# A Mamba-2 layer on one core: each head's diagonal product issued as two products of 64 rows of q

### Which function is being tuned?

```python
Acs = jnp.cumsum(Ac, axis=-1)
tri = jnp.tril(jnp.ones((q, q), bool))
Ldec = jnp.where(tri, jnp.exp(Acs[..., :, None] - Acs[..., None, :]), 0.0)
Y_diag = jnp.einsum('bcqhn,bcshn,bhcqs,bcshp->bcqhp', Cc, Bc, Ldec, Xc)
...
Y_off = jnp.einsum('bcqhn,bchpn,bhcq->bcqhp', Cc, prev, jnp.exp(Acs))
return (Y_diag + Y_off).reshape(b, l, h, p)
```

### What does the change do?

The product of each head goes out as two. The first takes the first 64 columns of `em` as weights and writes partitions 0 to 63 of `y_ps`, the second the last 64 columns and partitions 64 to 127. The moving tile, `xdt` of the head, is the same in both. The result and its place are the same, and so are the waits and the one increment at the end.

```diff
                 for h in range(HEADS):
-                    last = pe.matmul(y_ps[:, 0, h * HD:(h + 1) * HD], em[:, k % 2, h, :],
-                                     xdt[:, k % 2, h * HD:(h + 1) * HD], start=True, stop=True)
+                    for q in (0, P // 2):
+                        last = pe.matmul(y_ps[q:q + P // 2, 0, h * HD:(h + 1) * HD], em[:, k % 2, h, q:q + P // 2],
+                                         xdt[:, k % 2, h * HD:(h + 1) * HD], start=True, stop=True)
                 last.then_inc(sem["ydiag_done"], 1)
```

### What did one profiled run look like?

The page is one execution under the profiler, slowest core; times in us unless marked ns, Lnnn a source line. Parts: engine busy times, 40 slices in busy tenths (PEclk is TensorE's granted clock), DMA queues, the critical chain, the costliest instruction groups (busy, mean ns, idle before and its releaser), DMA issues. The chain is left out here.

```text
span 2853.2 us, 63037 instructions
## 1 busy us (share of the span) xinstructions
PE 2744.5 (96%) x17155; PEld 1771.9 (62%) x17155; DVE 2645.1 (93%) x4561; ACT 2484.3 (87%) x4904; POOL 2586.3 (91%) x2474
## 2 busy tenths in 40 slices
PE   2699999999999999999999999999999999999997
PEld 1356666666666666666666666666666666666665
DVE  5799999999999999999999999999999999999984
ACT  2698998998998999998998899998998898998874
POOL 3799999999999999999999999999999999999973
PEclk8899999999999999999999999999999999999998
DMA  1010110110110110110110110110111111111000
GB/s 54 24 39 25 47 47 25 47 48 25 47 46 26 47 47 25 47 48 25 47 47 25 48 47 25 47 47 26 47 47 37 35 47 36 36 47 38 19 32 31
DMA packets 78721, 110.19 MB, mean 39 GB/s; under 512 B 28912, under 2 KB 28912, under 8 KB 78192
## 3 DMA queue, kind: packets, MB, share of 16 engines
q1 hardware_dynamic: 78320, 105.63, 11.1%
HBM read 68.86 MB, written 33.55 MB: 36 GB/s over the span
## 5 line engine op out<-in xcount | busy, mean ns | idle before, releaser
L1156 POOL TENSOR_TENSOR acc<-acc,pr 128x504 f32<-128x504 f32 (+4 forms) x1104 | 1228.0, 1115 | 85.3 <-ACT pr L717 54.9
L970 DVE SCALAR_TENSOR_TENSOR acc<-u_ps,cw_sb,acc 128x504 f32<-128x504 f32 (+5 forms) x1656 | 1137.3, 693 | 21.1 <-issue 6.7
L717 ACT ACTIVATE pr<-a_ps,cw_sb 128x504 f32<-128x504 f32 (+2 forms) x1024 | 647.1, 674 | 47.9 <-POOL acc L1156 46.5
L469 PEld LDWEIGHTS y_ps<-xdt,em 128*128 128x128 f32 x4096 | 484.1, 192 | 66.4 <-issue 52.0
L469 PE MATMUL y_ps<-xdt,em 128*128 128x64 f32 x4096 | 503.2, 276 | 2.6 <-DVE yb L904 2.6
L405 PE MATMUL m_ps<-ynt,wo_sb 128*128 128x512 f16 x1536 | 354.5, 381 | 4.6 <-ACT rstd L571 2.3
L895 DVE SCALAR_TENSOR_TENSOR em<-d_ps,gm_btok 128x512 f32<-128x512 f32 x512 | 347.7, 679 | 11.7 <-ACT d_ps L625 11.3
L1078 POOL TENSOR_TENSOR yb<-yb,z 128x512 f32<-128x512 f32 x256 | 326.0, 1274 | 25.4 <-DVE yb L912 25.4
L1078 POOL TENSOR_TENSOR yb<-yb,dx 128x512 f32<-128x512 f32 x256 | 325.9, 1273 | 6.7 <-DVE yb L904 6.3
L625 ACT ACTIVATE d_ps<-d_ps 128x512 f32<-128x512 f32 x512 | 298.3, 583 | 22.3 <-PE d_ps L419 20.2
L353 PE MATMUL u_ps<-xn,w_sb 128*128 128x512 f16 x1152 | 282.6, 382 | 0.5 <-DVE acc L970 0.5
(11 more groups left out here) (134 smaller groups left out, 5472.4 us busy)
## 6 DMA issues: line engine op xcount, KB each, us to landing
xb<-in_x SPq DMA_DIRECT2D x64, 512.0 KB, 4.2
xr<-in_x SPq DMA_DIRECT2D x64, 512.0 KB, 3.7
out<-xr SPq DMA_DIRECT2D x64, 512.0 KB, 3.5
sum_s<-pieces SPq DMA_DIRECT2D x1536, 1.0 KB
sum_q<-pieces SPq DMA_DIRECT2D x1536, 1.0 KB
z<-in_w_in SPq DMA_DIRECT2D x1, 1160.0 KB, 5.3
z<-in_w_out SPq DMA_DIRECT2D x1, 512.0 KB, 5.9
cw_sb<-in_conv_w SPq DMA_DIRECT2D x1, 22.5 KB, 5.0
```

The costliest lines, as they stand in the source:

```text
L469: last = pe.matmul(y_ps[:, 0, h * HD:(h + 1) * HD], em[:, k % 2, h, :], xdt[:, k % 2, h * HD:(h + 1) * HD], start=True, stop=True)
L717: last = act.activation(pr[:, add % NPR, r:r + nr, u0:u1], src[:, r:r + nr, u0:u1], ACT.Copy, scale=w)
L970: last = dve.scalar_tensor_tensor(dst, src[:, r:r + nr, u0:u1], w, dst, ALU.mult, ALU.add)
L1156: last = pool.tensor_tensor(dst, dst, pr[:, q % NPR, r:r + nr, u0:u1], ALU.add)
```

### What were the times without the change?

| | |
|---|---|
| time, median of 3 | 2856.87 us (2856.84 to 2856.91) |
| the profiled execution | 2854.89 us, span 2853.2 us |
| PE (TensorE matmul) busy | 2744.5 us, 96% of the span |
| PEld (TensorE weight load) busy | 1771.9 us, 62% |
| DVE (VectorE) busy | 2645.1 us, 93% |
| POOL (GpSimd) busy | 2586.3 us, 91% |
| ACT (ScalarE) busy | 2484.3 us, 87% |
| granted TensorE clock, mean | 0.989 of full speed |

### What was expected?

The prediction took TensorE to bound the kernel where the change acts, with VectorE limiting the gain: 2857 - 62 us of VectorE's waits = 2795 us, plus a few microseconds of remaining waits, 2800 us; range 2770 to 2872 us, 8 chances in 10.

### Faster or slower?

Run time stayed within half a per cent, down by 0.19%.

The changed kernel takes 2850.93 us (median of 12 runs, 2848.33 to 2852.56) against 2856.86 us for the kernel before (12 runs, 2854.65 to 2859.72). The ratio is 0.9981, with a 95% interval of 0.9973 to 0.9988: some 6 us, or 0.2%.

The account below looks back on a forecast made before the run.

Parts of the forecast that it names:

- TensorE was packed: TensorE's pieces follow almost without a gap; a chunk's diagonal product holds it about 1.9 us, 486 us of the span.
- the halves overlap: In the diagonal product, neighbouring half loads overlap: 32 pairs take 1.1 us plus 0.1 us, returning 0.7 us a chunk, 180 us.
- VectorE's waits for TensorE: VectorE waits for TensorE 4.6 + 4.1 us of 400 us, 2.2%; losing these waits saves 62 us of 2853.
- VectorE, with GpSimd close behind, then sets the pace: Once its waits for TensorE are gone, VectorE, 93% busy, limits the kernel at 2795 us, or 2800 us with remaining waits.
- The way to the other side: Diagonal product's halves don't overlap, loads keep 1.86 us, switching adds 0.15 us a chunk, 38 us: 2895 us; slower, chance 0.24.
- faster by over 0.2%: Whole kernel's time falls by more than 0.2%, with 2800 us predicted; chance 0.68.
- no change: Whole kernel's time stays within 0.2% of the kernel before; chance 0.08.

### Why the time hardly moved, and where the prediction failed

The main cause: the step of the loop, 42.6 us, is set by a ring through ScalarE and GpSimd that holds no TensorE work, and TensorE's own step with full-width products was 42.3 us, just below it. The split gave TensorE back 158 us, 0.62 us a chunk, and the step went from 42.57 to 42.60 us. With seven of the eight heads' diagonal products left out as well the kernel was no faster (2862.5 us, ratio 1.0011 to the kernel before). The ring is shown by four cuts of the changed kernel, whose 2851 us is their measure. ScalarE shortened by 0.75 us a step between its wait for GpSimd's `xc` (the layer norm's centred input times `rstd`) and its first product for a convolution tap: 2808.8 us. Two like instructions of ScalarE ahead of that wait: 2851.4 us. GpSimd shortened by 1.09 us a step between that tap product and `xc`: 2793.5 us. GpSimd shortened by 0.95 us a step elsewhere: 2851.4 us.

Step by step:

- *That TensorE was packed and the diagonal product took 1.9 us a chunk, at the pace of its weight loads.* The times were right; that being packed is the same as setting the end was not. With GpSimd's product of `xc` and `rstd` on one of its two halves, the kernel with full-width products fell to 2836.1 us, so TensorE was not the first limit, though it was busy for 99.6% of the time. It was the second one, 0.3 us a step away.
- *That the halves overlap and TensorE gets back 0.7 us a chunk, 180 us.* Right in kind, and a little high: 32 half loads took 1.01 us where 16 full ones took 1.86 us, the product 0.98 us instead of 1.90 us ahead of a state product and 1.08 us instead of 1.73 us between full-width ones, and TensorE's busy time fell by 158 us, 0.62 us a chunk (from a trace with all matmul records). The Trainium skill, "TensorE: Matmul & The Clock Gate", Part 3, says that products with few output rows, each on its own group of columns, run concurrently in the array. With that the trace agrees, for two halves of 64 columns in float32: 32 half-width products go by in about half the time of 16 full-width ones (0.98 and 1.90 us).
- *That VectorE's waits for TensorE, 62 us over the span, would vanish and give 2795 to 2800 us.* This step failed: it counted VectorE's waits for TensorE as time that the kernel would win. Waits of an engine that is not in the ring are its slack: the one for `xdt` stayed (23.4 to 23.8 us in 2000 us), the one for `xr` halved (20.0 to 10.0 us), and the one for `ynt` took its place (7.4 to 16.5 us); in all 63.7 and 64.3 us. They sum to what is left of the step, whoever is named.
- *That VectorE, with GpSimd close behind, then sets the pace.* Wrong for VectorE, by the same mistake of taking a busy share for a limit: with 0.8 us a step less work, taken out of two of its convolution taps, it left the kernel at 2853.4 us, a ratio of 0.9976 where the change alone has 0.9981. Half right for GpSimd: only one stretch of its work counts.
- *The way to the other side, halves that do not overlap, 2895 us.* It did not happen: the 32 half loads took 1.01 us and not 1.86 us.
- *That the time would be 2800 us, between 2770 and 2872 us, and faster by over 0.2% with 0.68.* The time, 2850.9 us, lies in the range, but only because the range was wide enough to hold the kernel before as well (2856.9 us). The gain is 6 us, a tenth of the 57 us forecast: 0.19%, just inside what I had called no change and given 0.08.

The 6 us that were won come from the emptying of the pipeline. With the product split only in the last steps, some 20 of 256 chunks, the kernel took 2852.4 us, ratio 0.9981, as with the full change. There TensorE and VectorE take turns on the last chunks and TensorE is waited for. Two products that took 2.78 and 3.65 us there took 1.15 us each. Not all of that is the split: the kernel before had the lower granted clock from 2825 us on (0.50), and the changed one kept the full clock up to 2830 us. I estimate 1.6 of these 4.1 us for the width, from the 1.97 us of a full-width product at the full clock; how the 6 us divide is open.

A rule for reading a page of the profile bears on this. The Trainium skill, "Perfetto Trace Analysis", Identifying the Most-Contended Engine, says to optimise the engine with the highest occupancy first, but to judge TensorE's headroom by its FLOPs against the peak and by the busy share of its weight loads, as the matmul busy share is a poor measure. Its warning fits: TensorE's matmuls were busy for 96% of the span, and taking 6% of that time away moved the kernel by 0.2%. Its rule would lead to the wrong engine here. With TensorE's loads at 62% the highest occupancy is VectorE's, 93%, and 0.8 us a step less of its work won nothing (2853.4 us), while 0.75 us a step off ScalarE, at 87%, moved the time by 1.5% (2808.8 against 2850.9 us).

### What carries over to other kernels?

In a pipelined loop, find the ring before costing a change: start at a wait that comes in every step, go back through the engine that ended it as far as that engine worked without a gap, and on, until you are at the same wait one step earlier. Only work inside the stretches of the ring shortens the step, here by 0.69 of 0.75 us and 0.96 of 1.09 us taken out, until the next limit binds; here the next one was TensorE's own 42.3 us. Once its product was split, the step came down to 41.6 us with VectorE 98% busy; what binds there was not tested. A faster engine outside the ring can still pay where the pipeline empties, and it may pay later, when the ring has been shortened: the split was worth 0.2% in this kernel and 1.5% with GpSimd's product halved.

### What did the runs show of the hardware that was not expected?

- In the tail the granted clock seems to decide more than the number of columns. From 2825 to 2840 us the kernel before had the lower level, and the changed kernel had the full clock up to 2830 us. The two last diagonal products went from 2.78 + 3.65 = 6.43 us to 2 x 1.15 = 2.30 us, 4.13 us less. At the full clock, where a full-width one is busy for 1.97 us in the loop, the split alone would have given an estimated 2 x (1.97 - 1.15) = 1.64 us. The windows of 5 us (columns: busy us of PE, PEld, DVE, ACT and POOL, then the granted clock), before and after:

```profile
2820.00:2825.00 5.00, 3.79 (x26) 2.81 (x25) 3.50 (x6) 3.08 (x4) 2.92 (x3) 0.90 0.28 105
2825.00:2830.00 5.00, 3.25 (x10) 2.22 (x11) 1.38 (x2) 1.85 (x5) 1.69 (x2) 0.50 0.00 2
```

```profile
2820.00:2825.00 5.00, 3.79 (x50) 2.66 (x48) 4.07 (x7) 2.65 (x4) 2.11 (x2) 1.00 0.28 105
2825.00:2830.00 5.00, 2.78 (x46) 1.86 (x42) 1.78 (x4) 2.29 (x6) 3.35 (x4) 1.00 0.00 2
```

  TensorE was busy for 3.79 us of the first window in both, and only the kernel before lost the clock. The changed one had lost it earlier, behind a wait of 4.21 us for a DMA transfer, near 2797 us. So how much of the 6 us is width and how much is the clock's moment is open; the run with the split in the tail alone had the full clock from 2820 to 2835 us as well.
- Less work on TensorE can go with a lower clock and no gain: with the diagonal product of one head of eight the step went from 42.60 to 42.68 us, and in every second step the clock fell, to 0.57 over 4 us in the one shown, behind a stretch in which TensorE was busy for 2.46 of 4 us. In the next step two stretches with 2.68 and 2.67 busy us followed each other and the clock stayed full. That the clock made the step longer was not isolated.
